# Attention in steps of one row tile: a buffer of its own for the turned q and k, and the second half of the heads carried into the next step

## The chip, the cores and the metric

One core of one Trainium2 chip runs the program. Its engines work at once, each through its own list of instructions in order: TensorE (PE in the profile: matmuls; PEld: loads of weights), VectorE (DVE), ScalarE (ACT), GpSimd (POOL), and SyncE (SP), which here only issues transfers. An engine waits for another on semaphores. The metric is the device time of one execution in microseconds (us), lower is better.

## The reference, cut to what matters

A block with x of 4 x 1024 rows of 512: local attention, residual and layer norm, then eight experts of which each row takes two, plus a shared expert, residual and layer norm. The change lies in the attention:

```python
q = l2norm((x @ Wq.T) per head) * q_scale        # 8 heads of 128
k = l2norm((x @ Wk.T) per head) * k_scale
v = x @ Wv.T
sim  = 8 * q . k over this block of 128 rows and the one before, masked
attn = softmax(sim)
o    = (attn @ v) * sigmoid(x @ Wg.T + bg)
y    = layernorm(x + o @ Wo.T)
```

## The kernel before

The 4096 rows are 32 tiles of 128. A step `s` works on three tiles at once: it projects tile `s` (q, k, v in pieces q0, k0, q1, k1 of 512 columns and v0, v1, v2; index 0 is heads 0 to 3, index 1 heads 4 to 7), does the attention of tile `u = s - 1`, and the out-projection and the layer norm of tile `w = s - 2`. Steps 0 to 5 are written out, steps 6 to 31 are 13 turns of a loop whose body holds an even and an odd step. After step 31 a closing part finishes the attention of tile 31 and goes over into the experts. Every engine has its own `step` function, and the order of the calls in it is the order in which that engine works; there is no planner. From step 4 on the routing (which two experts a row takes) is done once for two tiles: `route_choose` on VectorE at the end of even steps, `route_rank`, `route_shift` and `route_slots` in odd steps, and `scatter_records` (four indirect transfers issued by GpSimd) at the end of odd steps.

Most matmuls are done as three, with a high part and a low part of both inputs. So each operand is split: a high copy, mostly by ScalarE (`heads_T` for q and k, `o_high` for the attention's output), and the rest by VectorE (`heads_low` for q, `o_low`) or GpSimd (`keys_low` for k).

q and k come out of the projection with rows on the partitions, and the scores need them turned. For one half `g` of the heads the way is: ScalarE squares (`squares`), VectorE sums (`sums`), GpSimd takes the power -1/2 (`power`), VectorE scales into `qkn` (`scale`), VectorE turns 32 x 32 blocks into the tile `tq` (`turn_heads`, L1574), SP writes `tq` to memory (`qk_d`, L536) and, when that has landed, reads it back with the blocks in their places into `qkT[:, 1 - g]` (L541, four transfers). Then come `heads_T` (L1037 to L1043: q scaled in place, `qTh`, `kTh`), `heads_low` (L1597) and `keys_low` (L842). The softmax weights `p` go the same way: `mask_max` (L1610), `exps` (L1049), `gate_scale` (L1621, L1626), `normalise` on GpSimd (L833), `turn_p` into the same `tq`, write to `p_d`, read into `pT`, and the matmuls `values` (L1383). `tq` is one tile: each of the four turns of a step waits until the write of the turn before has landed (`tq_out`).

`o_high` and `o_low` split what `values` left, `project_out` (L1406) multiplies it by Wo in two halves of the columns, `add_rows`, `row_stats`, `finish_rows` do the residual and the norm, and `add_gate` (L1640, L1643) ends VectorE's step by taking the gate's columns out of the bank of v2; `gate_exp` and with it `exps` of the next step wait for that. `v_copy` on ScalarE takes v out of its banks; the next step's q0 and k0 use these banks and wait for it.

## Time and profile before

| what | us |
|---|---|
| three runs, median (lowest, highest) | 1734.15 (1731.91, 1738.81) |
| the profiled execution, its own time | 1730.89 |
| its span, first to last instruction | 1729.1 |
| busy in the span: PE / DVE / POOL / ACT | 1510.4 / 1092.4 / 761.5 / 702.9 |

The profiled execution is one more execution, taken with the profiler. Its own time is 1.8 us more than its span. Busy shares are means over the attention's steps, which take about two thirds of the span, and the experts behind them; PE's matmuls are pipelined and overlap, so its busy time is more than its work.

### The profile page before, as it was taken

Reading aid. Unit: us, or ns where it says so; the run is one execution under the profiler, and the core shown is the slowest. Engines: PE = TensorE matmul, PEld = TensorE weight load, DVE = VectorE, ACT = ScalarE, POOL = GpSimd, SP = SyncE. Lnnn points to the kernel's source line nnn. Section 1 sums busy time; section 2 is a strip of 40 time slices with the busy share of each in tenths; the row PEclk is TensorE's granted clock in tenths of the full one; section 3 lists DMA queues with packets and bytes.
Section 4 is the critical chain, followed back from the end, with each engine's and each line's share of the span. In section 5 each row is a group of like instructions: output and inputs, shape, how many; then the busy total and the mean of one; then the engine's idle time right before and its main releaser. Section 6 shows DMA issues by size and latency. Waiting matters only on the chain.

```text
span 1729.1 us, 31876 instructions
## 1 busy us (share of the span) xinstructions
PE 1510.4 (87%) x8626; PEld 1294.2 (75%) x8627; DVE 1092.4 (63%) x2628; ACT 702.9 (41%) x1562; POOL 761.5 (44%) x701
## 2 busy tenths in 40 slices
PE   7598978888798888988889888885889999999997
PEld 6477767777687776877777777775778888888886
DVE  5557756567676666766667667674655555555476
ACT  3343333333332433323333343333555555555454
POOL 3333443343434444343443443432246555555376
PEclk9899999999999999999999999997999999999999
DMA  7454544444454444545445544557778888888895
GB/s 276 144 174 145 170 137 153 154 136 144 148 166 153 154 140 152 157 152 164 140 152 171 163 140 146 159 162 244 178 151 223 221 219 223 221 221 212 235 380 206
DMA packets 193122, 310.53 MB, mean 180 GB/s; under 512 B 21982, under 2 KB 104414, under 8 KB 192496
## 3 DMA queue, kind: packets, MB, share of 16 engines
q1 hardware_dynamic: 171520, 269.02, 48.1%
q0 software_dynamic: 20064, 40.86, 12.7%
q8 instruction: 24, 0.39, 0.1%
q10 hardware_dynamic: 1488, 0.04, 0.1%
q14 instruction: 26, 0.21, 0.0%
HBM read 195.15 MB, written 124.13 MB: 185 GB/s over the span
## 4 chain that ended last, share of the span: by engine, by line
DMA 31%; PE 24%; issue 12%; SPq 10%; DVE 10%; ACT 6%; POOL 5%; DVEq 1%; ACTq 0%; POOLq 0%
PE bank L1261 14%; DMA qk_d<-tq 12%; SPq L541 9%; DMA p_d<-tq 9%; PE bank L1289 7%; DMA qkT<-qk_d 5%; DVE tq L1574 2%; PE bank L1237 2%; POOL slot_d L812 2%; DVE qkn L1565 2%; POOL pp L833 2%; DVE pp L1610 2%; DVE ssum L1552 1%; ACT pp L1049 1%; DVE ssmax L1557 1%
## 5 line engine op out<-in xcount | busy, mean ns | idle before, releaser
L1334 PE MATMUL bank<-wh,xh 128*128 128x512 f32 (+2 forms) x896 | 342.3, 382 | 94.1 <-ACT vv L1070 48.8
L1334 PE MATMUL bank<-wl,xh 128*128 128x512 f32 (+2 forms) x896 | 333.0, 372 | 0.0
L1334 PE MATMUL bank<-wh,xl 128*128 128x512 f32 (+2 forms) x896 | 332.3, 371 | 0.0
L1334 PEld LDWEIGHTS bank<-wh,xh 128*128 128x128 f32 x896 | 173.0, 193 | 147.9 <-ACT vv L1070 61.5
L1037 ACT ACTIVATE qkT<-qkT,qks 128x512 f32<-128x512 f32 x64 | 46.4, 724 | 443.8 <-DMA qkT<-qk_d 443.8
L1383 PE MATMUL bank<-pT,vv 128*128 128x128 f32 x1024 | 138.9, 292 | 80.4 <-DVE ol L1631 39.5
L842 POOL TENSOR_TENSOR kTl<-qkT,kTh 128x512 fp32r<-128x512 f32 x64 | 82.9, 1295 | 272.9 <-ACT kTh L1043 272.9
L1383 PEld LDWEIGHTS bank<-pT,vv 128*128 128x128 f32 x1024 | 128.0, 203 | 98.8 <-DMA pT<-p_d 93.1
L827 POOL TENSOR_TENSOR rnorm<-ssmax,nhalf 128x4 f32<-128x4 f32 x128 | 132.1, 1032 | 156.9 <-DVE ssmax L1557 149.9
L833 POOL TENSOR_TENSOR pp<-pp,gs 128x1024 f32<-128x1024 f32 x64 | 121.5, 1898 | 179.5 <-DVE gs L1626 179.2
L1049 ACT ACTIVATE pp<-pp,neg_mx 128x256 f32<-128x256 f32 x256 | 127.1, 498 | 177.5 <-DVE neg_mx L1610 177.5
L1334 PEld LDWEIGHTS bank<-wh,xl 128*128 128x128 f32 x896 | 173.1, 193 | 30.0
L1334 PEld LDWEIGHTS bank<-wl,xh 128*128 128x128 f32 x896 | 173.3, 193 | 24.2
L1597 DVE TENSOR_TENSOR qTl<-qkT,qTh 128x512 fp32r<-128x512 f32 x64 | 74.3, 1161 | 127.2 <-ACT qTh L1039 127.2
L1406 PE MATMUL bank<-woh,oh 128*128 128x256 f32 (+1 forms) x512 | 150.2, 293 | 3.3 <-DVE ol L1631 3.3
L1406 PE MATMUL bank<-wol,oh 128*128 128x256 f32 (+1 forms) x512 | 145.9, 285 | 0.0
L1406 PE MATMUL bank<-woh,ol 128*128 128x256 f32 (+1 forms) x512 | 145.5, 284 | 0.0
L916 POOL DMA_INDIRECT bx<-x_d,idxc x71 | 80.5, 1134 | 129.7 <-DVE idxc L1940 114.3
L1574 DVE STREAM_TRANSPOSE tq<-pp 128x1024 f32<-128x1024 f32 x64 | 79.7, 1245 | 75.5 <-POOL pp L833 49.1
L1832 DVE TENSOR_TENSOR gg<-bank,gg 128x256 f32<-128x256 f32 x103 | 43.7, 424 | 129.4 <-ACT gg L1141 129.3
L1025 ACT ACTIVATE sq<-bank 128x512 f32<-128x512 f32 x128 | 75.3, 588 | 110.6 <-DVE ssum L1552 66.5
L1574 DVE STREAM_TRANSPOSE tq<-qkn 128x1024 f32<-128x1024 f32 x64 | 79.7, 1245 | 62.8 <-DMA p_d<-tq 47.9
(224 smaller groups left out, 3771.8 us busy)
## 6 DMA issues: line engine op xcount, KB each, us to landing
w_raw<-in_w2T SPq DMA_DIRECT2D x71, 512.0 KB
qk_d<-tq SPq DMA_DIRECT2D x64, 512.0 KB, 3.3
qkT<-qk_d SPq DMA_DIRECT2D x256, 128.0 KB, 2.9
p_d<-tq SPq DMA_DIRECT2D x64, 512.0 KB, 3.3
pT<-p_d SPq DMA_DIRECT2D x256, 128.0 KB, 2.9
eo_d<-zero_d SPq DMA_DIRECT2D x36, 256.0 KB, 3.3
xt<-in_xT SPq DMA_DIRECT2D x33, 256.0 KB, 3.3
xr<-in_x SPq DMA_DIRECT2D x32, 256.0 KB, 2.9
```

Source lines behind the costliest of these rows:

```text
L541: sp.dma_start(dst[b * R:(b + 1) * R, :, :], src[:, b, :].rearrange("(a r) n -> r a n", a=B))\
L827: pool.tensor_tensor(rnorm[:, :], ssmax[:, :], nhalf[:, :], ALU.pow).then_inc(rn_s, 1)
L833: pool.tensor_tensor(pp[:, g * HPG:(g + 1) * HPG, :], pp[:, g * HPG:(g + 1) * HPG, :], gs[:, g * HPG:(g + 1) * HPG].unsqueeze(2).to_broadc ...
L842: pool.tensor_tensor(by_block(kTl[:, upar, heads, :]), turned_heads(g, 1), by_block(kTh[:, upar, heads, :]).bitcast(F32), ALU.subtract).th ...
L916: pool.indirect_dma_start(out=bx[:, b, :], out_offset=None, in_=x2_d, in_offset=bass.IndirectOffsetOnAxis(idxc[:, b, :], 0)).then_inc(bxg_ ...
L1049: ins = act.activation(pp[:, h, :], pp[:, h, :], ACT.Exp, bias=neg_mx[:, h:h + 1], scale=-1.0, accum_out=esum[:, h:h + 1])
L1261: mm = pe.matmul(bank[2 + par][:, :], a[:, par, c, :], b[:, c, :], start=(c == 0 and k == 0), stop=(c == DC - 1 and k == 2))
L1289: mm = pe.matmul(bank[6 + par][:, :], a[:, par, m, :], b[:, m, :], start=(m == 0 and k == 0), stop=(m == IC - 1 and k == 2))
L1334: mm = pe.matmul(b[:, 0:n], a[:, par, c, :], wt[:, c, cols], start=(c == 0 and k == 0), stop=(c == DC - 1 and k == 2))
L1383: mm = pe.matmul(psO[:, hh * P:(hh + 1) * P], vv[:, k, g * HPG + hh, :], pT[:, :, 2 * hh + k, :], start=(k == 0), stop=(k == 1))
L1406: mm = pe.matmul(out, a[:, h, :], b[:, h, cols], start=(h == 0 and k == 0), stop=(h == H - 1 and k == 2))
L1574: dve.transpose(tq[:, :, :, :].rearrange("p b n c -> p n b c"), src).then_inc(tq_s, 1)
```

## The change

The turned q and k get a buffer of their own. From step 1 on `turn_heads` writes into `qkT[:, 0]` and `turn_p` into `tq`; each has its own count of landed writes (`th_out`, `tp_out`). Both halves of q and k are read back into `qkT[:, 1]`, so a read must wait for the lows of the half before.

On SP, `turn_heads` becomes `write_heads` and `read_heads`, and the read of the second half stands at the start of the next step, behind the stores of finished rows. The work on that half (`heads_T`, `heads_low`, `keys_low` of `(u, 1)`) moves into the next step too, as do `values(u, 1)`, `o_high`, `o_low` and `v_copy` of the second half. Within a step PE now does the out-projection's first half ahead of the second scores and its second half ahead of `values(u, 0)`; VectorE does `mask_max(u, 1)` behind `turn_heads(s, 0)`, and `sums(s, 2)` ahead of the second `gate_scale`. `add_gate` waits for the projection in place of the copy of v. The same instructions run, as many as before.

```diff
...
         tq_s = sem("tq_s")
-        tq_out = sem("tq_out")
+        tp_out = sem("tp_out")
+        th_out = sem("th_out")
         qk_in = [sem(f"qk_in{g}") for g in range(2)]
...
-            return qkT[:, 1 - g, :, k, :, :].rearrange("p a h c -> p h a c")
+            return qkT[:, 1, :, k, :, :].rearrange("p a h c -> p h a c")
+        def heads_buffer(s, g):
+            if isinstance(s, int) and s == 0:
+                return tq[:, :, :, :], tp_out, g
+            return qkT[:, 0, :, :, :, :].rearrange("p b j h c -> p b (j h) c"), th_out, 2 * s - 2 + g
+        def p_buffer(u, g):
+            return tq[:, :, :, :], tp_out, 2 * u + g + 2
...
-            def write_blocks(n, dst):
+            def write_blocks(n, buffer, dst):
+                src, out_s, _ = buffer
                 sp.wait_ge(tq_s, n + 1)
                 settled(sp)
-                sp.dma_start(dst, tq[:, :, :, :].rearrange("p b j c -> p b (j c)")).then_inc(tq_out, 16)
+                sp.dma_start(dst, src.rearrange("p b j c -> p b (j c)")).then_inc(out_s, 16)
+            def written(buffer):
+                _, out_s, count = buffer
+                sp.wait_ge(out_s, 16 * count + 16)
+                settled(sp)
...
-            def turn_heads(s, g, first):
-                n = turned_before(s, 2 * g + 1)
+            def write_heads(s, g, first):
                 if not first:
...
                     settled(sp)
-                write_blocks(n, qk_d[g])
-                sp.wait_ge(tq_out, 16 * n + 16)
-                settled(sp)
-                if not first:
-                    sp.wait_ge(q_lo, 2 * s + g - 1)
+                write_blocks(turned_before(s, 2 * g + 1), heads_buffer(s, g), qk_d[g])
+            def read_heads(s, g, first):
+                written(heads_buffer(s, g))
+                if not (first and g == 0):
+                    sp.wait_ge(q_lo, 2 * s + g)
                     settled(sp)
-                    sp.wait_ge(k_lo, 2 * s + g - 1)
-                elif g == 1:
-                    sp.wait_ge(wog_s, 2)
-                settled(sp)
-                read_blocks(qkT[:, 1 - g, :, :, :, :].rearrange("p a j h c -> p a (j h c)"), qk_d[g], qk_in[g])
+                    sp.wait_ge(k_lo, 2 * s + g)
+                    settled(sp)
+                read_blocks(qkT[:, 1, :, :, :, :].rearrange("p a j h c -> p a (j h c)"), qk_d[g], qk_in[g])
...
                     settled(sp)
-                write_blocks(turned_before(u + 1, 2 * g), p_d[g])
+                write_blocks(turned_before(u + 1, 2 * g), p_buffer(u, g), p_d[g])
...
-                sp.wait_ge(tq_out, 16 * turned_before(u + 1, 2 * g) + 16)
-                settled(sp)
+                written(p_buffer(u, g))
                 if first and g == 0:
...
+                if attn_on:
+                    read_heads(s - 1, 1, u_first)
                 if middle or s + 1 < NT:
...
                     read_p(s - 1, 0, u_first)
-                turn_heads(s, 0, first)
+                write_heads(s, 0, first)
+                read_heads(s, 0, first)
                 if attn_on:
...
                     read_p(s - 1, 1, u_first)
-                turn_heads(s, 1, first)
+                write_heads(s, 1, first)
                 if out_on:
...
             u = NT - 1
+            read_heads(u, 1, False)
             load_rows(u, 1, True)
...
                     normalise(s - 1, 0)
+                    keys_low(s - 1, 1, 1 - par)
                 power(4 * s, first=(not middle and s == 0))
...
                     row_power(s - 2)
-                keys_low(s, 1, par)
                 if not middle and s == 1:
...
             normalise(NT - 1, 0)
+            keys_low(NT - 1, 1, 1)
             pool.wait_ge(f_hi, 1)
...
                     act.wait_ge(gate_centred, 2)
-                q = qkT[:, 1 - g, :, 0, :, :].rearrange("p a h c -> p a (h c)")
+                q = qkT[:, 1, :, 0, :, :].rearrange("p a h c -> p a (h c)")
                 act.activation(q, q, ACT.Copy, scale=qks[:, 0:1]).then_inc(qk_hi, 1)
...
                 act.wait_ge(proj, projected(s, "v2"))
+                if wait:
+                    act.wait_ge(z_read, s + 1)
                 act.activation(vv[:, par, HPG + 2:H, :], psY[:, 0:GRP // 2], ACT.Copy).then_inc(v_s, 1)
...
                 u_first = not middle and s == 1
+                w_first = not middle and s == 2
                 if first:
...
                     heads_T(0, 0, 0, False)
-                    heads_T(0, 1, 0, False)
                     weight_high(6)
...
                 exps(u, 0)
+                if not u_first:
+                    o_high(w, 1, w_first)
+                    v_copy(u, 1, 1 - par, True)
+                heads_T(u, 1, 1 - par, middle)
                 squares(s, 0, 4 * s)
...
                 squares(s, 3, 4 * s + 3)
+                o_high(u, 0, u_first)
                 heads_T(s, 0, par, middle)
-                o_high(u, 0, u_first)
                 v_copy(s, 0, par, True)
-                heads_T(s, 1, par, middle)
-                o_high(u, 1, u_first)
-                v_copy(s, 1, par, True)
...
             exps(u, 0)
+            o_high(u - 1, 1, False)
+            v_copy(u, 1, u % 2, True)
+            heads_T(u, 1, u % 2, True)
             act.wait_ge(sh_in, 16)
...
                     gate_of_wo(1)
+                    project(s, "k0", par, False)
                     scores(u, 0, True)
...
                     scores(u, 0, False)
+                    values(w, 1, w_first)
                     project(s, "q0", par, False)
-                project(s, "k0", par, False)
+                    project(s, "k0", par, False)
+                    project_out(w, w_first, group=counted, halves=(0,))
                 scores(u, 1, u_first)
-                if out_on:
-                    project_out(w, w_first, group=counted, halves=(0,))
                 project(s, "q1", par, False)
                 project(s, "k1", par, False)
-                values(u, 0, u_first)
                 if out_on:
...
                         pe.wait_ge(rt, routed(counted, 17))
+                values(u, 0, u_first)
                 project(s, "v0", par, False)
...
                 project(s, "v2", par, False)
-                values(u, 1, u_first)
...
             scores(u, 0, False)
+            values(u - 1, 1, False)
             project_out(u - 1, False, halves=(0,))
...
-            def turn_blocks(n, src):
-                if not (isinstance(n, int) and n == 0):
-                    dve.wait_ge(tq_out, 16 * n)
+            def turn_blocks(buffer, src):
+                dst, out_s, count = buffer
+                if not (isinstance(count, int) and count == 0):
+                    dve.wait_ge(out_s, 16 * count)
                     settled(dve)
-                dve.transpose(tq[:, :, :, :].rearrange("p b n c -> p n b c"), src).then_inc(tq_s, 1)
+                dve.transpose(dst.rearrange("p b n c -> p n b c"), src).then_inc(tq_s, 1)
...
                 settled(dve)
-                turn_blocks(turned_before(s, 2 * g + 1),
+                if isinstance(s, int) and s == 1 and g == 0:
+                    dve.wait_ge(wog_s, 2)
+                turn_blocks(heads_buffer(s, g),
                             qkn[:, :, :].rearrange("p j (h b c) -> p (j h) b c", b=B, c=R))
...
                 settled(dve)
-                turn_blocks(turned_before(u + 1, 2 * g),
+                turn_blocks(p_buffer(u, g),
                             pp[:, g * HPG:(g + 1) * HPG, :].rearrange("p h (k b c) -> p (h k) b c", b=B, c=R))
...
-                dve.wait_ge(v_s, 2 * s + 2)
+                if first:
+                    dve.wait_ge(v_s, 2)
+                else:
+                    dve.wait_ge(proj, 7 * s + 7)
                 if not first:
...
                 heads_low(0, 0, True)
-                heads_low(0, 1, True)
                 dve.wait_ge(consts, 8)
...
                 gate_scale(u, 0, u_first)
+                if out_on:
+                    o_low(w, 1)
+                turn_p(u, 0)
+                heads_low(u, 1, u_first)
                 sums(s, 0)
-                turn_p(u, 0)
                 scale(s, 0, attn_on)
                 sums(s, 1)
-                mask_max(u, 1, 1 - par, u_first)
-                scale(s, 1, attn_on)
-                turn_heads(s, 0)
                 if out_on:
...
                         route_rank(group, psT[0][:, DG - D // 2:], group + 1)
+                scale(s, 1, attn_on)
+                turn_heads(s, 0)
+                mask_max(u, 1, 1 - par, u_first)
+                sums(s, 2)
                 gate_scale(u, 1, u_first)
-                sums(s, 2)
                 turn_p(u, 1)
...
                 turn_heads(s, 1)
-                heads_low(s, 0, False)
                 if u_first:
...
                     row_stats(w, par, w_first)
+                heads_low(s, 0, False)
                 o_low(u, 0)
...
                     route_slots(group)
-                heads_low(s, 1, False)
-                o_low(u, 1)
                 add_gate(s, par, early=(not middle and s < 2))
...
             mask_max(u, 0, u % 2, False)
+            gate_scale(u, 0, False)
+            o_low(u - 1, 1)
+            turn_p(u, 0)
+            heads_low(u, 1, False)
             add_rows(u - 1, 0, 0)
-            gate_scale(u, 0, False)
-            turn_p(u, 0)
             dve.wait_ge(f_hi, 1)
...
```

In the rows below, names are as in the rows of the profile: `out<-in`.

VectorE at the start of a loop step, from the first gate factor on, before:

```order
L1621 SCALAR_TENSOR_TENSOR gden<-ez,esum 128x4
L1626 RECIPROCAL gs<-gden 128x4
L1549 ISA
L1552 TENSOR_REDUCE ssum<-sq 128x4
L1557 TENSOR_SCALAR ssmax<-ssum 128x4
L1572 ISA
L1574 STREAM_TRANSPOSE tq<-pp 128x8x4x32
L1565 TENSOR_TENSOR qkn<-bank,rnorm 128x512
```

The same place with the change:

```order
L1652 SCALAR_TENSOR_TENSOR gden<-ez,esum 128x4
L1657 RECIPROCAL gs<-gden 128x4
L1660 REGISTER_ALU
L1662 TENSOR_TENSOR ol<-bank,oh 128x512
L1601 ISA
L1603 STREAM_TRANSPOSE tq<-pp 128x8x4x32
L1624 ISA
L1626 ISA
L1628 TENSOR_TENSOR qTl<-qkT,qTh 128x512
L1577 ISA
L1580 TENSOR_REDUCE ssum<-sq 128x4
L1585 TENSOR_SCALAR ssmax<-ssum 128x4
```

The low part of the attention's output and that of q, both of the second half, now stand between the gate factor and the first sums; the turn of p stands ahead of the sums.

ScalarE at the end of an even loop step, before:

```order
L1057 ACTIVATE oh<-bank 128x512
L1060 REGISTER_ALU
L1065 ACTIVATE vv<-bank 128x512
L1031 REGISTER_ALU
L1037 ACTIVATE qkT<-qkT,qks 128x4x128
L1038 REGISTER_ALU
L1039 ACTIVATE qTh<-qkT 128x512
L1043 ACTIVATE kTh<-qkT 128x512
L1054 REGISTER_ALU
```

ScalarE at the start of a loop step with the change, behind the four exponentials of the first half:

```order
L1078 ACTIVATE oh<-bank 128x512
L1081 ISA
L1089 ACTIVATE vv<-bank 128x256
L1090 REGISTER_ALU
L1093 ACTIVATE vv<-bank 128x256
L1050 REGISTER_ALU
L1052 ISA
L1058 ACTIVATE qkT<-qkT,qks 128x4x128
L1059 ISA
L1060 ACTIVATE qTh<-qkT 128x512
L1064 ACTIVATE kTh<-qkT 128x512
```

The six operations on the second half stood at the end of a step, the three on q and k first; now they stand behind the first exponentials of the next one, ahead of its first squares, with the copies first.

SP in a loop step with the change, from the last write to the loads of the next step:

```order
L548 DMA qk_d<-qkT 128x1024
L540 ISA
L540 DMA x_d<-xr 128x512
L540 DMA eo_d<-xr 128x512
L541 ISA
L541 DMA eo_d<-zero_d 16x4096
L553 ISA
L573 REGISTER_ALU
L559 DMA qkT<-qk_d 32x4x256 x4
L616 ISA
L616 DMA xt<-in_xT 128x4x128
```

Before, these four reads stood right behind the write; now the three stores of finished rows stand between.

## Rows read from the trace of the kernel before

**Rows 1.** VectorE's timeline: the last operation of steps 1, 5, 16 and 31.

```profile
92.26 0.16 DVE L1643 COPY xr<-bank 128x8 f32<-128x8 f32 x1
...
230.29 0.16 DVE L1643 COPY xr<-bank 128x8 f32<-128x8 f32 x1
...
638.39 0.16 DVE L1643 COPY xr<-bank 128x8 f32<-128x8 f32 x1
...
1173.83 0.15 DVE L1643 COPY xr<-bank 128x8 f32<-128x8 f32 x1
```

**Rows 2.** SP's timeline, end of step 17: start, us, engine, line, transfer.

```profile
665.66 1.73 SPq L541 DMA_DIRECT2D qkT<-qk_d  x4
667.56 0.37 SPq L529 DMA_DIRECT2D x_d<-xr  x1
...
669.92 0.41 SPq L598 DMA_DIRECT2D xt<-in_xT  x1
```

**Rows 3.** ScalarE's timeline, end of step 17 (in brackets idle, releaser).

```profile
670.11 0.72 ACT L1037 ACTIVATE qkT<-qkT,qks 128x512 f32<-128x512 f32 x1 [8.27 <-DMA qkT<-qk_d]
...
672.66 0.38 ACT L1070 ACTIVATE vv<-bank 128x256 f32<-128x256 f32 x1
```

**Rows 4.** VectorE's timeline, step 17 (odd), in order.

```profile
639.10 0.42 DVE L1610 CUSTOM_DVE_ANT_0 pp<-bank,mask 128x256 f32<-128x256 f32 x1 [0.34 <-DVE mask L1823]
...
641.78 0.16 DVE L1621 SCALAR_TENSOR_TENSOR gden<-ez,esum 128x4 f32<-128x4 f32 x1 [1.21 <-ACT pp L1049]
...
642.17 0.69 DVE L1552 TENSOR_REDUCE ssum<-sq 128x4 f32<-128x512 f32 x1
...
644.49 1.25 DVE L1574 STREAM_TRANSPOSE tq<-pp 128x1024 f32<-128x1024 f32 x1 [0.34 <-POOL pp L833]
...
649.68 1.25 DVE L1574 STREAM_TRANSPOSE tq<-qkn 128x1024 f32<-128x1024 f32 x1 [0.35 <-DVE qkn L1565]
...
656.01 0.67 DVE L1552 TENSOR_REDUCE ssum<-sq 128x4 f32<-128x512 f32 x1
...
658.00 0.69 DVE L1565 TENSOR_TENSOR qkn<-bank,rnorm 128x512 f32<-128x512 f32 x1 [1.12 <-POOL rnorm L827]
...
661.19 1.70 DVE L1597 TENSOR_TENSOR qTl<-qkT,qTh 128x512 fp32r<-128x512 f32 x1
...
662.81 0.41 DVE L1694 TENSOR_TENSOR xr<-bank,xr 128x256 f32<-128x256 f32 x1
...
665.13 0.55 DVE L1703 TENSOR_SCALAR xr<-xr,mv,rstd 128x520 f32<-128x520 f32 x1
...
667.16 0.17 DVE L1761 CAST slot_u<-slot_w 128x4 uint32<-128x4 f32 x1
...
671.67 0.69 DVE L1597 TENSOR_TENSOR qTl<-qkT,qTh 128x512 fp32r<-128x512 f32 x1 [4.35 <-ACT qTh L1039]
```

**Rows 5.** GpSimd's timeline: start of step 16, and late in step 17.

```profile
600.80 1.10 POOL L812 DMA_INDIRECT slot_d<-rec,slot_u  x1 [0.17 <-issue]
...
605.74 1.91 POOL L833 TENSOR_TENSOR pp<-pp,gs 128x1024 f32<-128x1024 f32 x1
...
661.04 1.30 POOL L842 TENSOR_TENSOR kTl<-qkT,kTh 128x512 fp32r<-128x512 f32 x1 [1.12 <-ACT kTh L1043]
```

**Rows 6.** VectorE's timeline, step 16 (even): finish_rows, and the last of route_choose.

```profile
630.34 0.55 DVE L1703 TENSOR_SCALAR xr<-xr,mv,rstd 128x520 f32<-128x520 f32 x1
...
634.02 0.17 DVE L1749 TENSOR_TENSOR both_e<-first_e,second_e 128x16 bf16<-128x16 f32 x1
```

**Rows 7.** Busy time by stretch: window, length, busy of each engine, PE clock, transfers.

```profile
638.55:673.36 34.81, 30.49 (x193) 26.38 (x193) 24.27 (x59) 12.29 (x32) 13.06 (x13) 1.00 0.50 158
609.90:613.30 3.40, 3.40 (x9) 2.61 (x9) 2.76 (x11) 1.90 (x8) 1.01 (x1) 0.53 0.38 154
```

**Rows 8.** Transfers by line, from the page: KB each, median us to landing.

```profile
xt<-in_xT SPq DMA_DIRECT2D x33, 256.0 KB, 3.3
xr<-in_x SPq DMA_DIRECT2D x32, 256.0 KB, 2.9
```

## The prediction

> **What bounds the kernel now.** I read the page first (its chain of work that ended last names the writes of the turned tiles before anything else), then the marks at which VectorE ends a step, then one odd step on every engine, from its start to its end. From the end of step 5 to that of step 31 VectorE's last operation moves from 230.29 to 1173.83: 943.54 us for 13 pairs of an even and an odd step, 72.58 a pair [rows 1]. In a pair PE is not the limit: in the odd step it is busy for 30.49 of 34.81 us, and part of that is overlap [rows 7].
>
> The end of the step shows what is. SP starts the four reads of the second half of q and k at 665.66, ScalarE begins on them at 670.11, having waited 8.27 us for the transfer, and VectorE, whose routing is over at 667.33, waits 4.35 us for its high part [rows 2 to 4]. Only behind that come `add_gate` at 673.2 and the next step's scores and exponentials. In front of those reads lie three more writes and reads of this step, one behind the other, since `tq` is one tile and SP waits for every write before it issues the read. So the step is a chain of transfers with hand-overs between, and all three compute engines wait at its end.
>
> **The change, part by part.** Nothing is added to the instructions; the sum is a new loop. With two buffers a turn of q and k no longer waits for the write of p, nor the other way round, and the second read, with the work on it, is one step's start away from where it is needed. What is left in the way is VectorE's own list: it starts `mask_max` when `add_gate` is done, and from there each item waits for ScalarE or GpSimd and back. I walk that list through a step, with zero at the start of `add_gate`'s last operation (L1643).
>
> Odd step:
> - the first exponentials are over, and the gate factor starts, at 641.78 - 638.39 = 3.39; the factor is done at 642.17, so 3.78 [rows 1, 4].
> - GpSimd multiplies p, VectorE turns it: the turn ends at 644.49 + 1.25 = 645.74, 3.57 behind the factor: 7.35 [rows 4].
> - `heads_low(u, 1)`. ScalarE's six operations that stood at the step's end (from 670.11 to 672.66 + 0.38, 2.93 us [rows 3]) now follow the exponentials: 3.39 + 2.93 = 6.3. GpSimd's low part of k then runs for 1.30, to 7.65. VectorE's low part of q would take 0.69, but took 1.70 where it started beside that operation, and ended 0.55 behind it [rows 4, 5]. I charge that: 7.65 + 0.55 = 8.2.
> - sums, power, scale. From 656.01 to 658.00 + 0.69 it is 2.68, and the next operation starts 0.08 before that end, so 2.6; twice: 13.4. In the second gap of 1.12 `add_rows` (0.41) and the rank have room [rows 4].
> - the turn of q and k with the settling before it, 0.35 + 1.25 = 1.6: 15.0.
> - `mask_max(u, 1)`, exponentials, squares: from 639.10 to the sums at 642.17, 3.07; the sums 0.87 (1.99 less the idle 1.12); the gate factor 0.39: 19.35 [rows 4].
> - p again, 3.57; scale 0.6; sums to scale 2.6; turn 1.6: 27.7.
> - from `add_rows` at 662.81 to the last of the routing at 667.33, 4.52, and `heads_low(s, 0)` between, 0.69 less the overlap, 0.61: 32.85. `add_gate` up to L1643, 0.15: **33.0**.
>
> Even step. The scatter of the odd step before starts when the slots are known, about zero, and holds GpSimd for 605.74 - 600.80 = 4.94; then p's product 1.91, settling 0.34 and the turn 1.25: 8.45 [rows 4, 5]. The late read comes in here: SP may store when the rows are finished, 1.65 before the end of the odd step's routing (665.68 to 667.33), so at -1.8; its three stores and the way to the next issue take 669.92 - 667.56 = 2.36, and issue to use of a read 670.11 - 665.66 = 4.45: 5.0 [rows 2 to 4]. The tile of x that is loaded behind those stores takes 3.3 us to land where another load of its size takes 2.9 [rows 8], so the stores may hold the reads back by 0.4: 5.4. Three operations of ScalarE at no more than 0.72, 7.5, and the low parts, 1.30 + 0.55: 9.4. From there to the last turn it is the odd step's 27.7 - 8.2 = 19.5: 28.9. The end has the choice in place of shift and slots, 3.85 (630.34 to 634.19) for 2.20 (665.13 to 667.33): 4.52 + 1.65 + 0.61 + 0.15 = 6.9, so **35.8** [rows 4, 6].
>
> A pair is 68.8, 3.8 less than 72.58; 13 pairs give 49. Steps 2 to 5 take 230.29 - 92.26 = 138.0 now [rows 1]; without routing a step is 33.0 - 1.65 = 31.35, and the choice in step 4 and the slots in step 5 add 3.3 and 1.65: 130.4, a gain of 7. Step 1 should gain an early step's 2, and the closing part lose the 2 that the work on the last second half takes there: nothing together, give or take 5. The sum is 56: 1730.9 for the profiled execution becomes 1675; the median of the runs lies 3.3 above it: **1678 us**.
>
> Costs that no row shows: the statistics of a row (`row_stats`) may now run beside GpSimd's low part of k. Its price is nothing or that whole operation, 1.30 a step, 39 in all. I take nothing: the sums at 642.17, of the same width, ran beside GpSimd's product in 0.69 and elsewhere in 0.67 [rows 4]. The turn written into `qkT` in place of `tq`, and the write from there, have the same shapes; I take no cost. What is no longer hidden is the routing, 3.85 in even steps: it ran in VectorE's wait of 4.35, which is gone.
>
> The Trainium skill (SBUF — State Buffer, Who interferes with whom) says that VectorE and GpSimd share one pair of ports as an exclusive lock, taken by a VectorE instruction with two SBUF inputs against a GpSimd one that reads SBUF, and that the later one waits it out. The row of 1.70 agrees. By that page both low parts, put side by side into the loop, would cost their sum, 0.69 + 1.30, where the row's 1.30 + 0.55 stands in my walk: 0.1 a step, 4 us in all.
>
> **The rivals.**
> - *PE takes part of it back.* k0 now waits for ScalarE's copies of v, behind the exponentials, and v0 for scales that come late. After a wait at 609.9 the clock stood at 0.53 of full, the lower of its two levels, for 3.4 us, so 1.7 us of work lost [rows 7]. Against: PE's 30.49 leave 3.9 in a step of 34.4. If two more such stretches come in each pair and half of their 3.4 us reaches VectorE, it is 1.7 x 13 = 22: about 1700. The missed hand-overs (some twenty in a step, 0.05 each makes 1.0) end there too.
> - *PE becomes the bound.* The list on VectorE would have to be shorter than I walk it: a pair of 2 x 30.5 = 61 would give 11.6 x 13 = 151 and some 16 in the early steps: 1567. The Trainium skill (Perfetto Trace Analysis, Identifying the Most-Contended Engine) ranks engines by how full they are, which here would leave PE as next. Against it stands that most of VectorE's idle time in my list is round trips which nobody shortens.
> - *Nothing moves.* The second read of the even step waits for `finish_rows`, which is nearly VectorE's last work; if in both kinds of step the work on q and k stays last, the step keeps its length: 1734. For it: in the even step I find no slack between 5.4 and the low parts.
> - *Slower.* The reads stand behind three stores of 256 KB and share one target for both halves. Each us by which they land later goes into the even step whole, and into the odd step beyond 0.4: there the rows are finished 3.30 before the choice ends, so the read is there at -3.45 + 2.36 + 4.45 + 0.4 = 3.8, and ScalarE comes to it at 6.3 - 3 x 0.72 = 4.15. From 2.1 us later on the gain is gone; at twice the 4.45 it is 4.45 + 4.05 - 3.8 = 4.7 a pair the other way, +61: 1795. Against: the 3.3 beside 2.9 [rows 8].
>
> **How the numbers follow.** As walked, with 1 us either way in each of 30 steps (1648 to 1708): 0.58. PE's share or missed hand-overs (1700 to 1722): 0.22. PE as bound (down to 1567): 0.05. Nothing: 0.07. Slower: 0.08. The range 1648 to 1722 holds the first two, 0.8. A measurement of this kernel tells changes above 0.5%, about 9 us. Faster: 0.85; same 0.07; slower 0.08.
>
> **What would show it.** Right: the marks of L1643's counterpart stand 68 to 70 us a pair apart, even steps longer than odd by about 2.8; no wait of VectorE's turns for a landed write; ScalarE's wait for the second read gone in odd steps and under 2 us in even ones; VectorE waiting for GpSimd's product and the exponentials instead. Wrong: VectorE's low part of q waiting for ScalarE again, at the start of a step; or PE without a gap; or the low clock in each step.

## The result, and the profile after

| | before | with the change |
|---|---|---|
| median of 4 runs, us (lowest, highest) | 1733.03 (1730.58, 1738.81) | 1689.40 (1688.48, 1693.87) |
| span of the profiled execution, us | 1729.1 | 1687.7 |
| ratio of the runs, 95% interval | | 0.9749 (0.9718 to 0.9779) |

The kernel is 2.5% faster: 44 us, where 56 were forecast. It lies in the range, 11 us above the forecast itself. The instructions are as many as before, and PE's busy time hardly moves. From the page of the changed kernel, the span, PE's busy time, the chain that ended last by engine, and the two loads behind the stores (KB each, median us to landing):

```profile
span 1687.7 us, 31876 instructions
PE 1505.9 (89%) x8626; PEld 1298.7 (77%) x8627; DVE 1021.8 (61%) x2628; ACT 703.9 (42%) x1562; POOL 763.5 (45%) x701
...
PE 28%; issue 21%; DVE 19%; POOL 10%; DMA 9%; ACT 7%; SPq 3%; DVEq 1%; ACTq 0%; POOLq 0%
...
xt<-in_xT SPq DMA_DIRECT2D x33, 256.0 KB, 4.3
xr<-in_x SPq DMA_DIRECT2D x32, 256.0 KB, 4.7
```

The same line of the chain, from the page of the kernel before:

```profile
DMA 31%; PE 24%; issue 12%; SPq 10%; DVE 10%; ACT 6%; POOL 5%; DVEq 1%; ACTq 0%; POOLq 0%
```

The chain is now one of the compute engines and of the hand-overs between them, and transfers are 9% of it, where they were 31%. The loads that stand behind the stores and the reads take 4.3 and 4.7 us where they took 3.3 and 2.9 [rows 8]; what they wait for was not taken apart. The marks of VectorE, the last operation of steps 1, 5, 17, 18 and 31 (the rows that answer to [rows 1]):

```profile
85.00 0.15 DVE L1677 COPY xr<-bank 128x8 f32<-128x8 f32 x1
...
216.92 0.16 DVE L1677 COPY xr<-bank 128x8 f32<-128x8 f32 x1
...
636.77 0.15 DVE L1677 COPY xr<-bank 128x8 f32<-128x8 f32 x1
...
674.73 0.15 DVE L1677 COPY xr<-bank 128x8 f32<-128x8 f32 x1
...
1126.84 0.16 DVE L1677 COPY xr<-bank 128x8 f32<-128x8 f32 x1
```

From step 5 to step 31 it is 909.92 us, 69.99 a pair, where it was 943.54 and 72.58 [rows 1]. From all 27 marks between, odd steps are 33.12 us and even ones 36.87 (before: 34.85 and 37.73). So the 41.4 us of the span divide into 33.6 in the loop, 6.1 in steps 2 to 5, 7.5 in step 1, and a tail behind the last mark that is 5.6 longer (560.86 for 555.27); step 0 took 0.2 longer.

Now the start of one even step (18, from 636.77) and of the odd one behind it (19, from 674.73), in which the second half of q and k arrives. SP:

```profile
636.04 0.55 SPq L541 DMA_DIRECT2D eo_d<-zero_d  x1
637.49 1.76 SPq L559 DMA_DIRECT2D qkT<-qk_d  x4
...
672.43 0.56 SPq L541 DMA_DIRECT2D eo_d<-zero_d  x1
673.43 1.76 SPq L559 DMA_DIRECT2D qkT<-qk_d  x4
```

ScalarE, which takes that half as soon as its exponentials, `o_high` and v are done:

```profile
640.89 0.37 ACT L1093 ACTIVATE vv<-bank 128x256 f32<-128x256 f32 x1
645.57 0.72 ACT L1058 ACTIVATE qkT<-qkT,qks 128x512 f32<-128x512 f32 x1 [4.31 <-DMA qkT<-qk_d]
...
678.79 0.37 ACT L1093 ACTIVATE vv<-bank 128x256 f32<-128x256 f32 x1
679.05 0.72 ACT L1058 ACTIVATE qkT<-qkT,qks 128x512 f32<-128x512 f32 x1
```

GpSimd, with the scatter's first instruction and the product of p:

```profile
637.38 1.10 POOL L832 DMA_INDIRECT slot_d<-rec,slot_u  x1 [3.79 <-DVE slot_u L1794]
...
642.33 1.91 POOL L853 TENSOR_TENSOR pp<-pp,gs 128x1024 f32<-128x1024 f32 x1
...
678.73 1.89 POOL L853 TENSOR_TENSOR pp<-pp,gs 128x1024 f32<-128x1024 f32 x1 [8.55 <-DVE gs L1657]
```

VectorE, whose list runs through all of them (the counterpart of [rows 4]):

```profile
644.59 1.25 DVE L1603 STREAM_TRANSPOSE tq<-pp 128x1024 f32<-128x1024 f32 x1 [3.14 <-POOL pp L853]
647.20 0.69 DVE L1628 TENSOR_TENSOR qTl<-qkT,qTh 128x512 fp32r<-128x512 f32 x1 [1.37 <-ACT qTh L1060]
647.99 0.69 DVE L1580 TENSOR_REDUCE ssum<-sq 128x4 f32<-128x512 f32 x1
...
680.98 1.25 DVE L1603 STREAM_TRANSPOSE tq<-pp 128x1024 f32<-128x1024 f32 x1 [1.63 <-POOL pp L853]
682.14 0.83 DVE L1628 TENSOR_TENSOR qTl<-qkT,qTh 128x512 fp32r<-128x512 f32 x1
682.89 0.67 DVE L1580 TENSOR_REDUCE ssum<-sq 128x4 f32<-128x512 f32 x1
```

In the odd step the read starts 1.30 us ahead of the mark, ScalarE finds it there, and the first sums start 8.16 us behind the mark. In the even step the read starts 0.72 behind the mark, ScalarE waits 4.31 us for it, and the sums start at 11.22. Over the 13 even steps of the loop ScalarE waited in each, 1.12 to 4.31 us, 2.35 on average; the read was in use 6.13 us after its issue (4.9 to 8.1), where before it was 4.45 [rows 2, 3]; the sums started at 10.23. In the 13 odd steps they started at 8.15 to 8.22 and ScalarE never waited.

### The profile page after: what moved, and what is told of

Same layout as the page of the kernel before. It is cut to its first block, busy times and chain, and to the rows that moved or that the text cites. A ratio compares the mean times of both kernels' runs of the same rounds, so it can differ in the third digit from the quotient of the medians.

```text
span 1687.7 us, 31876 instructions
## 1 busy us (share of the span) xinstructions
PE 1505.9 (89%) x8626; PEld 1298.7 (77%) x8627; DVE 1021.8 (61%) x2628; ACT 703.9 (42%) x1562; POOL 763.5 (45%) x701
## 3 DMA queue, kind: packets, MB, share of 16 engines
q0 software_dynamic: 20064, 40.86, 13.1%
## 4 chain that ended last, share of the span: by engine, by line
PE 28%; issue 21%; DVE 19%; POOL 10%; DMA 9%; ACT 7%; SPq 3%; DVEq 1%; ACTq 0%; POOLq 0%
PE bank L1288 15%; PE bank L1316 7%; POOL rnorm L847 5%; DVE qkn L1593 5%; POOL pp L853 4%; DMA qkT<-qk_d 4%; ACT pp L1070 4%; DVE qkT L1603 2%; PE bank L1264 2%; PE bank L1361 2%; DVE qTl L1628 1%; PE bank L1433 1%; DVE bn L1707 1%; SPq L559 1%; PE bank L1299 1%
## 5 line engine op out<-in xcount | busy, mean ns | idle before, releaser
L1361 PE MATMUL bank<-wh,xh 128*128 128x512 f32 (+2 forms) x896 | 349.2, 390 | 95.2 <-ACT vv L1093 48.3
L1361 PE MATMUL bank<-wl,xh 128*128 128x512 f32 (+2 forms) x896 | 337.9, 377 | 0.0
L1361 PE MATMUL bank<-wh,xl 128*128 128x512 f32 (+2 forms) x896 | 337.4, 377 | 0.0
L1361 PEld LDWEIGHTS bank<-wl,xh 128*128 128x128 f32 x896 | 177.0, 198 | 26.6
L1410 PE MATMUL bank<-pT,vv 128*128 128x128 f32 x1024 | 127.9, 279 | 16.4 <-DMA pT<-p_d 10.6
L1593 DVE TENSOR_TENSOR qkn<-bank,rnorm 128x512 f32<-128x512 f32 x128 | 87.3, 682 | 89.5 <-POOL rnorm L847 89.1
L1410 PEld LDWEIGHTS bank<-pT,vv 128*128 128x128 f32 x1024 | 122.8, 196 | 17.3 <-DMA pT<-p_d 11.0
L1288 PE MATMUL bank<-w13h,bh 128*128 x284 | 117.5, 414 | 0.2 <-DVE w13l L1564 0.2
L1580 DVE TENSOR_REDUCE ssum<-sq 128x4 f32<-128x512 f32 x128 | 86.5, 676 | 50.2 <-ACT sq L1046 49.8
L1288 PE MATMUL bank<-w13h,bl 128*128 x284 | 111.2, 391 | 0.0
```

The source lines that it names most:

```text
L1288: mm = pe.matmul(bank[2 + par][:, :], a[:, par, c, :], b[:, c, :], start=(c == 0 and k == 0), stop=(c == DC - 1 and k == 2))
L1361: mm = pe.matmul(b[:, 0:n], a[:, par, c, :], wt[:, c, cols], start=(c == 0 and k == 0), stop=(c == DC - 1 and k == 2))
L1410: mm = pe.matmul(psO[:, hh * P:(hh + 1) * P], vv[:, k, g * HPG + hh, :], pT[:, :, 2 * hh + k, :], start=(k == 0), stop=(k == 1))
L1580: dve.tensor_reduce(ssum[:, :], sq[:, :].rearrange("p (h d) -> p h d", d=P), AX_X, ALU.add)\
L1593: dve.tensor_tensor(qkn[:, j % 2, :].rearrange("p (h d) -> p h d", d=P), b[:, :].rearrange("p (h d) -> p h d", d=P), rnorm[:, :].unsqueeze ...
```

## The experiments

Theory A, that of the prediction: VectorE's in-order list, with the hand-overs it waits for, is the loop; it gains because the second half's read and split are moved from the end of the list to a place where they have a step's start to arrive in. Theory B: TensorE's own work is the loop by now. Theory C: what the even step lacks to the forecast comes from the late read, and from what runs beside it. Where steps are compared, they are differences of VectorE's marks as above.

**The second buffer and the order, apart.** `one_buffer` keeps the new order and writes all turns into the one `tq`; `buffers_only` has the buffers and counts of the change on the order of before (its edit is shown against the kernel before, where the order differs from the change's).

```diff
 def heads_buffer(s, g):
-    if isinstance(s, int) and s == 0:
-        return tq[:, :, :, :], tp_out, g
-    return qkT[:, 0, :, :, :, :].rearrange("p b j h c -> p b (j h) c"), th_out, 2 * s - 2 + g
+    return tq[:, :, :, :], tp_out, turned_before(s, 2 * g + 1)
 def p_buffer(u, g):
-    return tq[:, :, :, :], tp_out, 2 * u + g + 2
+    return tq[:, :, :, :], tp_out, turned_before(u + 1, 2 * g)
```

```diff
-                turn_heads(s, 1, first)
+                write_heads(s, 1, first)
+                read_heads(s, 1, first)
```

> The change's order with one buffer: all four turns of a step write into the one tile again and wait for the write before. Theory A (VectorE's list of work is the loop, and in the new order each write has landed before the next turn is due): the turns start no later, 1688 to 1696 us. Rival B (the second buffer is what gains): turns wait for landings again, 1712 to 1733.

> The order of before with the two buffers and both reads into one half of the tile. Theory A: SP still does four writes and reads one behind the other and the second read still ends the step, so 1724 to 1736 us, about the kernel before. Rival B (the buffer gains): 1690 to 1705.

Measured: `one_buffer` 1690.1 us, ratio 0.9756 (0.9733 to 0.9779), a pair of 70.06; `buffers_only` 1731.84 us, 0.9995 (0.9984 to 1.0005), a pair of 72.64. The buffer has no share in the gain that these runs could show; the gain comes with the order. VectorE's waits show why, between 190 and 1120 us (us in total, times, longest). Before:

```profile
DVE qTl L1597 <- ACT qTh L1039: 94.4, 26, 4.7
...
DVE tq L1574 <- DMA p_d<-tq: 41.7, 33, 2.7
...
DVE tq L1574 <- DMA qk_d<-tq: 22.4, 24, 2.1
```

With the buffers alone:

```profile
DVE qTl L1618 <- ACT qTh L1057: 162.0, 40, 6.2
```

The 64 us for landed writes are gone, and the wait for the high part of q behind the read is 68 us longer: one wait turned into the other. With the new order 1.9 us are left of the wait for the high part and nothing of the waits for landed writes; with one buffer it is 2.8 and 4.1 us.

**Which engine's list is the loop.** `vector_more` does the last of a step's four row sums on VectorE twice; `tensor_more` does half of the q0 pass on TensorE ahead of the whole one, whose first product starts the bank anew.

```diff
-                dve.tensor_reduce(ssum[:, :], ..., AX_X, ALU.add).then_inc(ss_s, 1)
+                for _ in range(2 if j == 3 else 1):
+                    dve.tensor_reduce(ssum[:, :], ..., AX_X, ALU.add).then_inc(ss_s, 1)
```

```diff
-                for c in range(DC):
+                for last in ((1, DC - 1) if name == "q0" and not first else (DC - 1,)):
+                    for c in range(last + 1):
```

> The changed kernel with one row sum of VectorE (the last of the four of a step, 0.68 us) done twice; nothing else is added. A (VectorE's in-order list with its hand-overs is the loop): each step longer by 0.7 to 0.75 us, 32 steps 22 to 24 us, 1709 to 1715 us. B (TensorE's own work is the loop by now): VectorE has 0.7 us to spare in a step and the time stays at 1687 to 1693 us.

> The changed kernel with half of the q0 pass done ahead of the whole one (6 products of 128x512, about 1.5 us by the trace's 3.03 us for 12; the result is the same, since the whole pass starts the bank anew). It stands ahead of TensorE's wait for ScalarE's values (1.1 to 2.7 us at the k0 pass). B (TensorE is the loop): 31 steps by 1.5 us = +46, 1733 to 1738 us. A (VectorE's list is the loop, TensorE waits there): the wait shrinks by what is added; at most 0.4 us shows in the steps whose wait is 1.1 us, 1688 to 1698 us.

Measured: `vector_more` 1714.29 us, ratio 0.9877 (0.9854 to 0.9899): 25 us more than the change for 32 operations of 0.68 us, a pair of 71.50. `tensor_more` 1690.15 us, 0.9747 (0.9731 to 0.9764), a pair of 69.94: six products more in each of 31 steps cost nothing. TensorE's busy time grew by 26 us (1505.9 to 1531.9), 0.84 a step and not the 1.5 expected; its granted clock was 0.976 over the span where it is 0.966 with the change. TensorE's waits between 190 and 1120 us, with the change and in `tensor_more`:

```profile
PE bank L1361 <- ACT vv L1093: 45.9, 26, 2.7
PE bank L1361 <- DVE qkn L1593: 40.7, 28, 2.1
```

```profile
PE bank L1362 <- DVE qkn L1594: 52.0, 34, 2.1
...
PE bank L1362 <- ACT vv L1093: 13.8, 13, 1.3
```

The added work went into the wait for v, 45.9 to 13.8 us; the wait for the scaled q and k grew by 11. A holds, and B falls. ScalarE's and GpSimd's lists were not lengthened. In the same stretch VectorE waits 127.5 us for GpSimd's product of p and 73.2 for ScalarE's squares and exponentials, so their work on these hand-overs stands in the loop too.

**The late read, and the scatter beside it.** `read_first` puts the read of the second half behind its own write again, ahead of the three stores. `scatter_later` leaves the read where the change has it and issues the group's scatter behind the second power of the next even step, where GpSimd waits some 6.5 us.

```diff
-                if attn_on:
-                    read_heads(s - 1, 1, u_first)
...
                 write_heads(s, 1, first)
+                read_heads(s, 1, first)
                 if out_on:
                     store_rows(s - 2, par)
```

```diff
                 power(4 * s + 1)
+                if j == 0 and middle:
+                    scatter_records(group - 1, range(G))
...
                 if j == 1 and group is not None:
-                    scatter_records(group, range(G))
```

> The change, with the read of the second half of q and k issued right behind its write, ahead of the three stores. Theory C: the read is over before the scatter starts and takes 4.5 us; ScalarE no longer waits for it in even steps, but the product of p still waits for the scatter, so 0.8 to 1.4 us in each of 13 even steps, 1671 to 1680 us. Rival D: the read gains by the stores alone, the same 4.5 us. Rival E (the read was never late enough to count, VectorE waits for p anyway): 1687 to 1691.

> The change, with GpSimd's four scatters of an odd step moved behind the second power of the next even step. Theory C (in even steps the scatter both holds the product of p and slows the transfers beside it): the late read of even steps takes 4.5 us from issue to use in place of 4.8 to 8.1, even steps 36.9 -> 34.8 to 35.4, 1664 to 1676 us. Rival D (the stores issued ahead of the read hold it back): the read takes as long as now, even steps lose at most 0.5, 1682 to 1690.

Measured: `read_first` 1677.01 us, ratio 0.9676 (0.966 to 0.9693), even steps 36.20 us (11 of 13 at 36.1), odd ones 33.12; the time is what C expected, and E falls. In `scatter_later` 1688.38 us, 0.9742 (0.9725 to 0.9758), even steps 36.93: no gain. That is not the time that C expected but D's, though the read did not take as long as with the change, which D rests on. `read_first` at the start of an even step (mark at 559.95), SP and then ScalarE:

```profile
558.36 1.73 SPq L559 DMA_DIRECT2D qkT<-qk_d  x4
560.26 0.37 SPq L540 DMA_DIRECT2D x_d<-xr  x1
```

```profile
564.07 0.37 ACT L1091 ACTIVATE vv<-bank 128x256 f32<-128x256 f32 x1
564.33 0.72 ACT L1056 ACTIVATE qkT<-qkT,qks 128x512 f32<-128x512 f32 x1
```

ScalarE goes from v to q without a wait. So the late read costs 12 us: 8.7 in the loop's pairs (69.32 for 69.99), 3.5 up to the end of step 5.

In `scatter_later` the second read of even steps is faster, 5.22 us from issue to use for 6.13. How much is the scatter's and how much the stores', the landing of the last of the four reads tells (means over 13 steps, from the first issue): 4.33 us before, behind no store; 4.91 in the odd steps of the change, behind the three stores, with no scatter beside it; 6.02 in its even steps, behind the same stores and beside a scatter; 5.11 in the even steps of `scatter_later`. So the stores hold the read back by 0.6 us (D) and the scatter by 0.9 to 1.1 (C). The second gate factor of an even step comes earlier too, 19.34 us behind the mark for 21.09. But look at what the scatter stands beside now, on GpSimd, SP and ScalarE:

```profile
583.82 1.10 POOL L832 DMA_INDIRECT slot_d<-rec,slot_u  x1 [0.18 <-issue]
...
587.77 0.96 POOL L832 DMA_INDIRECT slot_d<-rec,slot_u  x1 [0.30 <-issue]
```

```profile
586.09 0.34 SPq L548 DMA_DIRECT2D qk_d<-qkT  x1
593.21 1.25 SPq L559 DMA_DIRECT2D qkT<-qk_d  x3
```

```profile
599.80 0.72 ACT L1060 ACTIVATE qkT<-qkT,qks 128x512 f32<-128x512 f32 x1 [6.45 <-DMA qkT<-qk_d]
```

SP waits for the write of the first half until it may read it: 7.1 us from issue to issue here, 6.2 on average over the 13 even steps, where it is 3.3 in the even steps of the change. That of the second half, at 602.89 in the same step, needs no more than 3.9 (its read was issued at 606.78, behind three stores). The read behind the slow write is slow as well, 6.8 us from issue to use for 4.5. In the step shown the split comes so late that VectorE's low part of q waits 1.3 us at the end of the step. The price went with the scatter to the next transfers that a step depends on. The Trainium skill (DMA: Bandwidth & Descriptors, SWDGE vs HWDGE vs iDMA) says that GpSimd's transfers and SP's stand in different queues of each DMA engine, which serves them in turn; the 6.2 us beside the scatter agree, though no run here shows the turns themselves.

**Both moves, and the scatter in halves.** `read_and_scatter` joins the two; `read_and_halves` leaves two of the four scatter instructions at the start of the even step and puts the other two behind the second power.

```diff
                 power(4 * s + 1)
+                if j == 0 and middle:
+                    scatter_records(group - 1, range(G // 2, G))
...
-                    scatter_records(group, range(G))
+                    scatter_records(group, range(G // 2))
```

> The changed kernel with the second q/k read behind its write, ahead of the stores, and with the group's scatter behind the second power of the next even step, where GpSimd waits 6.5 us. C (the scatter's four transfers hold up whichever small transfers run beside them, so that its price goes with it): the write of the first q/k half takes 6 to 7 us in place of 3.3 in even steps, these stay at 35.5 to 36.5 us, 1673 to 1682 us. G (the scatter costs by what it keeps GpSimd from alone, the 1.5 us by which VectorE waits longer for the scaled p in even steps): even steps 34.5 us, 1648 to 1660 us.

> As the kernel with read and scatter moved, but with two of the group's four scatter instructions left at the start of the even step and two behind the second power. C: each place pays for half, and what of it is below the slack there is free: even steps 35 to 36 us, 1665 to 1677 us. If the price comes with the first transfer and not with their number: even steps 37 us, 1685 to 1692 us. G: 34.8 us, 1652 to 1665 us.

Measured: `read_and_scatter` 1682.73 us, ratio 0.9699 (0.9679 to 0.9718), even steps 36.51; `read_and_halves` 1663.72 us, 0.9589 (0.9573 to 0.9605), even steps 35.00, odd ones 33.14. The first lies at the upper edge of what C expected (36.5 us a step, 1682) and tells C from G: with the scatter out of the way of p's product, even steps are not at 34.5 us, so G alone falls. The second lies at the lower edge of what C expected (35 us a step, 1665) and inside what G did; by itself it decides nothing, but with the first it says that half of the scatter fits into the slack at each place. What the halving saves is not the write: beside two scatter instructions that takes 6.1 us until its read is issued (mean over the even steps), beside four 6.3. It is the read behind that write, in use 4.6 us after its issue where beside four it took 6.6. And two instructions at the step's start still leave p's product as early as none do: 3.95 us behind the mark, and 3.94 in `scatter_later`. GpSimd in an even step of `read_and_halves` (mark at 554.32):

```profile
556.32 0.98 POOL L830 DMA_INDIRECT slot_d<-rec,slot_u  x1 [0.30 <-issue]
558.29 1.89 POOL L851 TENSOR_TENSOR pp<-pp,gs 128x1024 f32<-128x1024 f32 x1 [0.98 <-DVE gs L1658]
...
567.42 1.06 POOL L830 DMA_INDIRECT slot_d<-rec,slot_u  x1 [0.18 <-issue]
568.79 0.96 POOL L830 DMA_INDIRECT slot_d<-rec,slot_u  x1 [0.30 <-issue]
```

GpSimd now waits for the gate factor, not the factor for GpSimd; p's product starts 3.97 us behind the mark where it was 5.56, and the first sums start at 562.55, 8.2 behind the mark, as in odd steps. What is left of the difference to an odd step, 1.86, is near the 1.65 by which the choice is longer than shift and slots [rows 4, 6].

**Two reorderings undone.** `sums_behind` puts the sums of q1 behind the second gate factor again, `out_behind` the out-projection's second half behind `values(u, 0)`, both as they stood before the change.

```diff
-                sums(s, 2)
                 gate_scale(u, 1, u_first)
+                sums(s, 2)
                 turn_p(u, 1)
```

```diff
+                values(u, 0, u_first)
                 if out_on:
                     project_out(w, w_first, halves=(1,))
...
-                values(u, 0, u_first)
                 project(s, "v0", par, False)
```

> The changed kernel with one of its reorderings undone: on VectorE the row sums of q1 (sums(s, 2)) stand behind the second gate factor again, as before the change, not ahead of it. A (VectorE's list with its waits): the 0.87 us of sums leave the wait for the exponentials (1.2 to 2.3 us) and go into the wait for GpSimd's product of p (2.3 us); the factor comes up to 0.87 us earlier and nothing else is later: 1675 to 1692 us, so no loss. H (the gain rests on this order, which kept VectorE busy while it waited for ScalarE): each step loses 0.87 us, 1710 to 1718 us.

> The changed kernel with another reordering undone: on TensorE the second half of the out-projection stands behind values(u, 0), as before the change. A: TensorE has slack and the scales for v0 are what it waits for anyway (0.7 to 1.3 us); 1686 to 1696 us. H (the order of TensorE's work carries part of the gain): TensorE waits for p's read there, 1 to 2 us in each step reach VectorE's end of step, 1715 to 1745 us.

Measured: `sums_behind` 1660.67 us, `out_behind` 1698.80 us. The kernel before took 1757.28 us beside these two, 23 above the other batches, so their ratios of 0.9457 (0.9437 to 0.9476) and 0.967 (0.9642 to 0.9698) say less of the change against them than their own steps do. `sums_behind` has odd steps of 31.93 and even ones of 36.03, 2.0 less a pair than the change. VectorE in the second half of a step, with the change (step 18, even) and then in `sums_behind` (step 19, odd; there the change's waits are 1.59 and 2.3 as well):

```profile
658.16 0.69 DVE L1580 TENSOR_REDUCE ssum<-sq 128x4 f32<-128x512 f32 x1 [1.60 <-ACT sq L1046]
...
658.96 0.15 DVE L1652 SCALAR_TENSOR_TENSOR gden<-ez,esum 128x4 f32<-128x4 f32 x1
...
661.66 1.25 DVE L1603 STREAM_TRANSPOSE tq<-pp 128x1024 f32<-128x1024 f32 x1 [2.33 <-POOL pp L853]
```

```profile
673.20 0.16 DVE L1652 SCALAR_TENSOR_TENSOR gden<-ez,esum 128x4 f32<-128x4 f32 x1 [1.12 <-ACT pp L1070]
...
674.40 1.17 DVE L1585 TENSOR_SCALAR ssmax<-ssum 128x4 f32<-128x4 f32 x1
675.88 1.25 DVE L1603 STREAM_TRANSPOSE tq<-pp 128x1024 f32<-128x1024 f32 x1 [0.31 <-POOL pp L853]
```

With the change the sums wait 1.60 us for the squares, which ScalarE makes behind the exponentials, and the factor waits behind the sums though the exponentials are done. With the factor first, GpSimd starts on p earlier, and the sums run while it works; the turn of p waits 0.31 in place of 2.33. That part of the change costs some 26 us in the loop. H falls, and A had the sign but not the size: it saw no loss in undoing the order, not a gain beyond 1675. Beside GpSimd's product `ssmax` took 1.17 us where it takes 0.17 alone, in all 26 steps of the loop, and ended 0.02 to 0.03 us behind the product each time; it still fits into the wait. The Trainium skill (SBUF — State Buffer, Who interferes with whom) counts `tensor_scalar` among the VectorE operations that can take the port pair which VectorE shares with GpSimd; the row agrees.

`out_behind` has pairs of 70.42, 0.43 more than the change: 6 us in the loop, with 21.8 us of new waits of TensorE for p's read. By its steps that is inside what A allowed (1689.4 and 6); the 1698.80 itself lies 3 us above A's range and below H's, and the level of this batch leaves open whether the difference is the edit's. In the steps the level hardly shows: the median odd step of `out_behind` is 33.12, as with the change.

`sums_behind` and `read_and_halves` beat the change by 26 and 24 us in the loop, by different waits; the two were not joined in a run.

**The tail.** `closing_load` puts the load of the shared expert's first weights ahead of the closing part's four reads; `halves_and_load` has it ahead of the closing row load in `read_and_halves`.

```diff
             u = NT - 1
+            sp.wait_ge(proj, 7 * u + 7)
+            sp.dma_start(sh_raw, w13T[E, :, :].rearrange("(c p) n -> p c n", p=P)).then_inc(sh_in, 16)
             read_heads(u, 1, False)
             load_rows(u, 1, True)
-            sp.wait_ge(proj, 7 * u + 7)
-            sp.dma_start(sh_raw, w13T[E, :, :].rearrange("(c p) n -> p c n", p=P)).then_inc(sh_in, 16)
```

> The changed kernel with the load of the shared expert's first weights (1 MB, over_low) ahead of the closing part's four reads of turned q/k. D (the tail's 5.6 us come from this load, issued 4.35 us after the last step's mark in place of at it, and 12.3 us under way in place of 5.8): its split starts some 5 to 8 us earlier against the mark, and the tail shrinks by 3 to 6 us, 1683 to 1687 us. E (they come from the last half's nine microseconds of own work, which the change moves behind the mark): the load ahead only makes the four reads later, the tail stays or grows, 1689 to 1694 us.

> The kernel with the second read behind its write and the scatter in two halves, with the same load ahead of the closing row load, which waits for the stores of two steps before (issue at 7.6 us after the mark). D: issue at about the mark, tail from 563 to 555 to 559 us, 1656 to 1661 us. E: no gain, 1663 to 1666 us.

Measured: `closing_load` 1688.37 us, ratio 0.9729 (0.9714 to 0.9743), tail 559.42; `halves_and_load` 1662.57 us, 0.9587 (0.9573 to 0.9601), tail 559.07 for 563.02, which its runs don't show: 1 us less than `read_and_halves`. The first lies between what D and E expected, and the second just below what E did; D is not borne out. ScalarE in the closing part, with the change (mark at 1126.84) and in `closing_load` (mark at 1127.78):

```profile
1138.16 0.72 ACT L1058 ACTIVATE qkT<-qkT,qks 128x512 f32<-128x512 f32 x1 [7.31 <-DMA qkT<-qk_d]
...
1143.53 1.91 ACT L1197 ACTIVATE sh13h<-over_low 128x2048 fp32r<-128x2048 f32 x1 [3.47 <-DMA over_low<-in_w13T]
```

```profile
1139.09 0.72 ACT L1058 ACTIVATE qkT<-qkT,qks 128x512 f32<-128x512 f32 x1 [7.29 <-DMA qkT<-qk_d]
...
1140.90 1.89 ACT L1197 ACTIVATE sh13h<-over_low 128x2048 fp32r<-128x2048 f32 x1
```

The weights are there at least 3.5 us earlier, and their split starts 13.1 us behind the mark for 16.7, but ScalarE has to come through the last half of q and k first, whose read is in use 11.3 us behind the mark either way, and the tail hardly moves. Before, that half was split ahead of the mark. With the change's order the tail was 557.6 (`one_buffer`) to 562.0 us (`vector_more`), one profiled execution each, and with the order of before 555.3 and, in `buffers_only`, 553.0; which of the works behind the mark makes up the difference was not settled.

## Why the prediction was right, and where it was off

- *What bounds the kernel*: right. VectorE's list with its hand-overs is the loop (`vector_more`, `tensor_more`), the wait of ScalarE for the second read is gone from odd steps, and in the loop no turn of VectorE waits for a landed write.
- *"With two buffers a turn of q and k no longer waits for the write of p"*: true, and worth nothing. `one_buffer` is as fast as the change; by the time the new order comes to a turn, the write before has landed (4.1 us of waits are left between 190 and 1120).
- *Odd step 33.0*: measured 33.12. The first sums were walked to 8.2 and start at 8.16; VectorE's low part of q, 0.83 us beside GpSimd's, ended at 682.97 in step 19, 0.55 behind it (681.13 + 1.29), as charged.
- *Even step 35.8*: measured 36.87. This is the term that was mis-sized. The late read was taken as issue to use 4.45 plus 0.4 for the stores, in use at 5.4; it took 6.13 and was in use at 6.8, so the first sums came at 10.23, not 9.4. That is 0.8 of the 1.07. The stores' 0.4 is 0.6; the step that failed is the scatter, whose price for a read beside it the walk put at nothing, and which holds it back by 0.9 to 1.1. The 0.4 was a difference of medians over all steps, of which only every second has a scatter at its start; these reads stand beside one each time. Without the late read (`read_first`) 0.67 of the 1.07 is gone and 0.4 stays. In step 10, where the read took 4.9, the step was 36.11 us, as in `read_first`: there p's product sets the pace behind the scatter, which starts 0.61 behind the mark, not at zero. A pair came out 1.2 too short, 15 us in the loop.
- *Steps 2 to 5 and step 1*: 7 forecast and 6.1 measured; for step 1, 2 forecast and 7.5 measured. It was taken as an early step, but in it VectorE waited three times before, 14.2 us in all, for a q half behind its read, and with the change once, 4.6 us.
- *Tail*: 2 forecast, 5.6 measured, as above.
- *Sum*: 56 - 15.4 (loop) - 0.9 (steps 2 to 5) + 5.5 (step 1) - 3.6 (tail) - 0.2 (step 0) = 41.4 us of the span. The errors partly cancel, by luck: the loop and the tail fell short by 19 us, and step 1 made up 5.5. The forecast also set the runs' median 3.3 us above the profiled execution; with the change it is 0.1 below (1689.40 and 1689.49), so the median came out 11 us above the forecast where the span is 15 off.
- *Signs given*: pairs of 68 to 70, met (69.99); even longer than odd by about 2.8, it is 3.75; ScalarE's wait in even steps under 2 us, missed (2.35 on average, above 2 in 7 of 13).
- *Rivals*: TensorE did not take the gain back; its wait for v (45.9 us) is slack, and its granted clock over the span was 0.966 where it was 0.970. The mechanism of "slower" is there in the even step, at 12 us instead of 61 and more.
- *What the walk did not question*: it took the order of sums and gate factor as given, 0.87 us ahead of the factor, and so left unseen the 26 us which that order costs.

## What to carry to other kernels

Find the engine whose in-order list closes the loop by adding a little work to each of two candidates: the one that pays whole stands in it, and a second buffer, or a faster neighbour, is worth only the wait that this list then meets next. In that list the operation on which another engine waits goes first, and work that itself has to wait goes into the time that the other engine needs. A burst of small scattered transfers slows whichever transfer the step depends on beside it, so it is moved in parts into places with slack, and price and gain are read on the transfer that now stands beside it.

## What the runs showed of the hardware

- Beside GpSimd's scatter a 512 KB write by SP needed 6.2 us until its read could be issued (mean of the 13 even steps of `scatter_later`), where the same write needs 3.3 in the changed kernel; with two of the four scatter instructions beside it, 6.1 (`read_and_halves`), so here two instructions cost the write as much as four.
- Four reads of 128 KB by SP landed 4.33 us after the first issue behind no store, 4.91 behind three stores of 256 KB, and 6.02 behind these stores and beside the scatter.
- VectorE's `ssmax` of four values a partition took 1.17 us beside GpSimd's product of p, ending with it, and 0.17 without it, while the sums beside the same product kept their 0.69.
